# Two heads in each half of the array's rows for scores and maxima, values of two tiles in one run

## The edit

Scores and maxima of attentions two and three now contract 64 rows at a time: a half of the rows holds two heads, and the two halves are two matmuls placed in different halves of the array, each into a PSUM bank of its own. `q1` has two copies instead of four, and attention three has its own `q3` and `mx3`. The slots of 32 rows are turned by 25 (`AT_SHIFT`), so that the shift's row is the first of a slot; the shift is then a plain transpose, of which ScalarE copies one row per head instead of 32. `probs` has three buffers instead of two, and values are run for two tiles of a group together (`due`). The units are spread anew: maxima in pairs, rooms 44 and 18 instead of 48 and 21, most maxima of attention two in the first phase, and shifts two steps after their last maximum.

```diff
-ROOM0, ROOM1 = 48, 21
-TURNS0 = (3, 4, 1, 0, 2, 3, 4, 1)
-TURNS1 = (3, 4, 3, 4)
+ROOM0, ROOM1, LAG = 44, 18, 2
+TURNS0, TURNS1 = (1, 0, 2), (4,)
...
+                (pairs if len(units) == 2 else single).append(units)
...
+        for i, units in enumerate(pairs):
+            (within[3] if i < 2 else behind).extend(units)
...
-    rest = [(0, early), (19, late), (19, more)]
+    early, more = maxima(0, new, 1), []
+    for g in range(G1 - 1):
+        units = maxima(1, n, g)
+        for j, k in enumerate(keys[g + 1]):
+            units.insert(3 * j + 2, k)
+        more += units
+    rest = [(0, keys[0]), (0, early), (3, more)]
...
-    queues = [(0, more), (4, maxima(1, n, 2)), (17, maxima(1, n, 3)), (28, maxima(0, ahead, 0))]
+    queues = [(2, more), (3, maxima(1, n, 3)), (25, maxima(0, ahead, 0))]
...
+def due():
+    out, waiting = [], []
+    for tile, _, _ in STEPS:
+        if not tile:
+            n = len(waiting)
+        elif len(waiting) == 2:
+            n = 2 if waiting[0][:3] == waiting[1][:3] else 1
+        else:
+            n = len(waiting) if waiting and waiting[0][3] == (1 if waiting[0][0] == "s3" else C - 1) else 0
+        out.append(waiting[:n])
+        waiting = waiting[n:] + ([tile] if tile else [])
...
-        q1 = sb("q1", [128, G1, 4, T], F32R)
+        q1 = sb("q1", [128, G1, 2, T], F32R)
+        q3 = sb("q3", [128, G1, 2, T], F32R)
-        probs = sb("probs", [128, 2, 4 * T])
+        probs = sb("probs", [128, 3, 4 * T])
+        mx3 = sb("mx3", [128, QT, 128])
...
-                    ins = mm(st[0:n, k % 3, :], k1[:, g, OFF[c]:OFF[c] + n], q1[:, g, hs, :], start=True, stop=True)
+            def scores(tile):
...
+                if k >= 2:
+                    e.wait_ge(p_ready, k - 1)
...
+                for half in range(2):
+                    r = slice(64 * half, 64 * half + 64)
+                    mm(st[0:n, (k + half) % 3, 0:w], kk[r, g, keys], qq[r, g, :, qs], start=layer == "s1", stop=True,
+                       tile_position=(64 * half, 0)).then_inc(st_ready, 1)
...
-                        mm(o, q1[:, g, h, qs], k1[:, g, cols], start=True, stop=True).then_inc(ring_ready, 1)
+                    o = ring(u), ring(("max1", m, g, i + 1))
+                    for half in range(2):
+                        r = slice(64 * half, 64 * half + 64)
+                        mm(o[half][:, 0:MXW[part]], q1[r, g, block, qs], k1[r, g, cols], start=True, stop=True,
+                           tile_position=(64 * half, 0)).then_inc(ring_ready, 1)
...
                 elif kind in ("shift1", "shift3"):
                     e.wait_ge(negmax_ready, NEG_AT[kind[5], m, u[2]])
-                    for q in range(QT):
-                        mm(o[:, q * 128:(q + 1) * 128], mx1[:, q, :], ident[:, :], start=(q == 0), stop=False, skip_group_check=True)
-                    for j in range(4):
-                        ins = mm(o, ident_r[:, :], q1[:, u[2], j, :], start=False, stop=(j == 3), skip_group_check=True)
-                    ins.then_inc(ring_ready, 1)
+                    turn(u, mx1 if kind == "shift1" else mx3)
...
-                if behind:
-                    values(behind)
-                behind = tile
+                for t in done:
+                    values(t)
...
-                if half == 0 and s >= 2:
-                    e.wait_ge(av_done, s - 1)
+                if half == 0 and s >= 3:
+                    e.wait_ge(av_done, s - 2)
```

More of the change, by code:

```diff
@@ L77, in spread @@
     out, owed = [], 0
-    for t, here in enumerate(events):
+    events = events + [[] for _ in range(LAG)]
+    for t, here in enumerate(events[:-LAG]):
         owed += sum(WEIGHT.get(u[0], 0) for u in here)
-        filled = []
+        single, pairs = [], []
         for first, queue in queues:
-            while t >= first and queue and owed + WEIGHT[queue[0][0]] <= room:
-                owed += WEIGHT[queue[0][0]]
-                filled.append(queue.pop(0))
-        owed = max(0, owed - room)
[L86 to L89, removed]
+            while t >= first and queue and owed + WEIGHT[queue[0][0][0]] <= room:
+                owed += sum(WEIGHT[u[0]] for u in queue[0])
+                units = queue.pop(0)
+                (pairs if len(units) == 2 else single).append(units)
+                if units[-1][3:] == (31,) and units[-1][::2] != ("max0", 1):
+                    events[t + LAG].append(("shift" + units[-1][0][3], *units[-1][1:3]))
+        owed = max(0, owed - room)
+        within, behind = ([], [], [], []), []
+        for (u,), at in zip(single, sorted(turns[i % len(turns)] for i in range(len(single)))):
+            (behind if at == 4 else within[at]).append(u)
+        for i, units in enumerate(pairs):
+            (within[3] if i < 2 else behind).extend(units)
+        out.append((within, here + behind))
+    return out, events[-LAG:]
 def maxima(layer, m, g):
-    return [(f"max{layer}", m, g, i) for i in range(32)] if 0 <= m < B else []
+    units = [(f"max{layer}", m, g, i) for i in range(32)] if 0 <= m < B else []
+    return [units[i:i + 2] for i in range(0, len(units), 2)] if layer == 1 else [[u] for u in units]
 NOWHERE = ([], [], [], [])
@@ L147, in first_phase, with second_phase @@
             steps += [(("s3", last, t - 13, c), NOWHERE, []) for c in range(2)]
-    assert not early and not late
-    return steps, more
-def second_phase(n, more):
+    assert not early and not any(u[0][0] == "k1" for u in more)
+    return steps, more, carried
+def second_phase(n, more, carried):
     last, new, ahead = n - 1, n + 1, n + 2
-    ev = [[] for _ in range(L1T)]
+    ev = carried + [[] for _ in range(L1T - len(carried))]
     ev[0] += [("av0", new, 1)]
@@ L164, in second_phase @@
     ev[16] += [("xnT2", new)]
-    for i, t in enumerate((17, 17, 18, 18)):
+    for i, t in enumerate((2, 3, 5, 7)):
         ev[t] += [("ctx", ahead, i)]
@@ L168, in second_phase @@
     ev[19] += [("lnXb", ahead)]
-    ev[23] += [("xnT0", ahead)]
+    ev[21] += [("xnT0", ahead)]
     for i in range(4):
-        ev[24 + i] += [("q0", ahead, i)]
+        ev[(22, 23, 25, 27)[i]] += [("q0", ahead, i)]
     for c in range(C):
-        ev[20 + 2 * c] += [("v0", ahead, c)]
+        ev[11 + 3 * c] += [("v0", ahead, c)]
     ev[30] += [("mask", new)]
[L175 to L181, removed]
+    ev[33] += [("lnC", last)]
+    ev[35] += [("lnCb", last)]
+    ev[38] += [("xnT4", last)]
+    ev[39] += [("router", last)]
+    ev[41] += [("gap", last)]
+    ev[43] += [("choose", last)]
     for g in range(G1 - 1):
-        ev[C * g + C - 2] += [("shift1", n, g + 1)]
         ev[C * g + C] += [("av1", 1, n, g)]
@@ L187, in second_phase @@
     ev = [[u for u in here if real(u)] for here in ev]
-    queues = [(0, more), (4, maxima(1, n, 2)), (17, maxima(1, n, 3)), (28, maxima(0, ahead, 0))]
-    ev = spread(ev, queues, ROOM1, TURNS1)
+    queues = [(2, more), (3, maxima(1, n, 3)), (25, maxima(0, ahead, 0))]
+    ev, carried = spread(ev, queues, ROOM1, TURNS1)
     assert not any(queue for _, queue in queues)
-    out = [(("s1", n, t // C, t % C) if 0 <= n < B else None, *ev[t]) for t in range(L1T)]
-    return out
+    return [(("s1", n, t // C, t % C) if 0 <= n < B else None, *ev[t]) for t in range(L1T)], carried
 def program():
-    steps = prologue()
+    steps, carried = prologue(), []
     for n in range(-1, B + 1):
-        first, more = first_phase(n)
-        steps += first + second_phase(n, more)
+        first, more, carried = first_phase(n, carried)
+        second, carried = second_phase(n, more, carried)
+        steps += first + second
     return steps
@@ L207 @@
 SEQ = {tile: s for s, tile in enumerate(TILES)}
-HALVES = [1 if tile[0] == "s3" and tile[3] == 1 else 2 for tile in TILES]
-FIRST = [sum(HALVES[:s]) for s in range(len(TILES))]
+FIRST = [2 * s for s in range(len(TILES))]
+def due():
[9 more added lines that the diff above has]
+        waiting = waiting[n:] + ([tile] if tile else [])
+    assert not waiting
+    return out
+FLUSH = due()
+LAST_READ = {}
+for _m in range(B):
+    LAST_READ["diag1", _m] = FIRST[SEQ["s1", _m, G1 - 1, C - 1]] + 2
+    LAST_READ["diag3", _m] = FIRST[SEQ["s3", _m, G1 - 1, 1]] + 2
 BY_ACT = ("v0", "v1", "xnT0", "xnT1", "xnT2", "xnT3", "xnT4", "attT1", "attT3", "q1", "q3", "k3",
@@ L243 @@
 SHIFT0 = [u for u in PIECES if u[0] == "shift0"]
-SHIFT13 = [u for u in PIECES if u[0] in ("shift1", "shift3")]
+SHIFT1, SHIFT3 = ([u for u in PIECES if u[0] == kind] for kind in ("shift1", "shift3"))
 PLACE = {u: i for i, u in enumerate(PIECES)}
+_seen = set()
+for _tile, _inside, _behind in STEPS:
+    assert not _tile or _tile[3] or ("shift" + _tile[0][1], *_tile[1:3]) in _seen, _tile
+    _seen.update(sum(_inside, []) + _behind)
 for _u in PIECES:
@@ L248 @@
     assert _u[0] != "max1" or _u[2:] not in ((1, 31), (2, 31), (3, 31)) or PLACE[_u] > PLACE["shift1", _u[1], _u[2] - 1], _u
-NEG = [u for u in PIECES if (u[0] in ("max0", "max1") and u[3] == 31) or (u[0] == "max3" and u[3] == 2)]
```

(55 more changed lines are left out.)

242 lines of the change are left out of this document (124 added, 118 removed).

## The program it belongs to

```python
# attention one: 8 heads of 64        x = x + xattn0(layernorm(x), ctx)
# low-rank + ternary feed-forward     x = x + ffn0(layernorm(x))
# attention two: 16 heads of 8, keys masked by a length
q = split_heads(queries @ Wq); k = split_heads(keys @ Wk); v = split_heads(values @ Wv)
scores = jnp.einsum('bhqd,bhkd->bhqk', q, k) / jnp.sqrt(jnp.float32(hd))
mask = jnp.arange(skv)[None, None, None, :] < valid_lens[:, None, None, None]
scores = jnp.where(mask, scores, NEG)
out = jnp.einsum('bhqk,bhkd->bhqd', jax.nn.softmax(scores, axis=-1), v)
# attention three: 16 heads of 8, causal, 256 keys; then a mixture of 8 experts
att = jnp.einsum('bhqd,bhkd->bhqk', q, k) / jnp.sqrt(jnp.float32(hd))
att = jax.nn.softmax(jnp.where(causal, att, -jnp.inf), axis=-1)
x = x + _attention(_layernorm(x, ln1_g, ln1_b), ...)
x = x + _token_moe(_layernorm(x, ln2_g, ln2_b), ...)
```

## Where the time went without the edit

| | before |
|---|---|
| median of 3 runs | 4858.66 us |
| profiled execution, its own time | 4853.97 us |
| its span in the trace | 4851.9 us |
| TensorE matmul busy | 4526.9 us (93%) |
| TensorE weight load busy | 2898.0 us (60%) |
| VectorE busy | 2946.3 us (61%) |
| ScalarE busy | 2659.3 us (55%) |
| GpSimd busy | 1233.7 us (25%) |
| granted TensorE clock, mean | 0.985 |

### One profiled run, no edit

How to read it: one execution, slowest core, us unless ns; L and a number is a source line. 1 busy time by engine, 2 the same in 40 slices (tenths; PEclk the granted TensorE clock), 3 DMA queues, 4 the chain that set the end, 5 groups by cost and what they waited for, 6 DMA issues and landing times. The chain is left out here.

```text
span 4851.9 us, 73358 instructions
## 1 busy us (share of the span) xinstructions
PE 4526.9 (93%) x27826; PEld 2898.0 (60%) x27826; DVE 2946.3 (61%) x5886; ACT 2659.3 (55%) x5172; POOL 1233.7 (25%) x1118
## 2 busy tenths in 40 slices
PE   6899999999999999999999999999999999896999
PEld 4565656565656556565656565565656565444777
DVE  5356574756666565647566665656575666364776
ACT  2346465555555464655555554646555555655777
POOL 3341404232322414041323223140413232000000
PEclk9999999999999999999999999999999999987999
DMA  1000000000000000000000000000000000001000
GB/s 45 2 8 2 8 3 2 7 4 8 4 8 4 8 4 8 3 5 5 4 8 4 8 4 8 4 8 3 6 3 4 8 3 1 3 3 46 18 15 12
DMA packets 22782, 37.87 MB, mean 8 GB/s; under 512 B 2514, under 2 KB 17522, under 8 KB 22450
## 3 DMA queue, kind: packets, MB, share of 16 engines
q1 hardware_dynamic: 20018, 27.09, 1.6%
q0 software_dynamic: 1344, 4.20, 0.3%
q10 hardware_dynamic: 1088, 2.10, 0.1%
HBM read 27.09 MB, written 6.29 MB: 7 GB/s over the span
## 5 line engine op out<-in xcount | busy, mean ns | idle before, releaser
L916 ACT ACTIVATE probs<-st 123x512 f32<-123x512 f32 (+2 forms) x2688 | 1507.1, 602 | 1090.2 <-PE st L662 669.0
L1171 DVE TENSOR_REDUCE mpart<-rg 128x1 f32<-128x400 f32 (+1 forms) x3072 | 1613.9, 570 | 386.7 <-PE rg L762 219.5
L531 POOL TENSOR_TENSOR prob_sum<-prob_sum,probs 123x1024 f32<-123x1024 f32 (+1 forms) x384 | 932.2, 2428 | 1111.4 <-ACT probs L916 1084.5
L762 PE MATMUL rg<-k,q 128*128 128x400 f32 (+1 forms) x2048 | 736.6, 405 | 102.8 <-POOL q L568 33.7
L762 PEld LDWEIGHTS rg<-k,q 128*128 128x128 f32 x2048 | 381.9, 191 | 378.8 <-DVE mpart L1171 125.5
L666 PE MATMUL st<-q,k 128*123 128x512 f32 (+1 forms) x1664 | 544.0, 407 | 1.4 <-ACT q L996 1.1
L703 PE MATMUL av<-probs,v 123*9 123x256 f32 (+1 forms) x6656 | 515.9, 381 | 0.0
L698 PE MATMUL av<-probs,v 123*64 123x256 f32 (+1 forms) x3328 | 450.7, 392 | 0.0
L657 PE MATMUL st<-q_hi,ctx_hi 128*123 128x512 f32 (+1 forms) x832 | 396.6, 477 | 6.7 <-DVE neg_shift L1190 6.7
L760 PE MATMUL rg<-ctx_hi,q_hi 128*128 128x400 f32 (+1 forms) x1024 | 394.9, 414 | 5.8 <-ACT v L953 3.0
L553 POOL TENSOR_TENSOR veps<-mv,eps 128x2 f32<-128x2 f32 x96 | 18.9, 197 | 1394.3 <-DVE mv L1092 1392.9
(11 more groups left out here) (237 smaller groups left out, 6876.8 us busy)
## 6 DMA issues: line engine op xcount, KB each, us to landing
scratch<-in_ctx SPq DMA_DIRECT2D x16, 799.5 KB
x_in<-in_x SPq DMA_DIRECT2D x16, 128.0 KB, 2.1
h_keep<-xnT_h SPq DMA_DIRECT2D x16, 128.0 KB, 1.7
x_keep<-xr SPq DMA_DIRECT2D x16, 128.0 KB, 1.8
h_raw<-h_keep SPq DMA_DIRECT2D x8, 256.0 KB, 2.8
w_raw<-in_w ACTq DMA_DIRECT2D x4, 512.0 KB, 8.2
w_raw<-in_w POOLq DMA_DIRECT2D x4, 512.0 KB, 11.9
acc<-x_keep SPq DMA_DIRECT2D x8, 256.0 KB, 2.7
```

Source lines behind the costliest of these rows:

```text
L531: e.tensor_tensor(prob_sum[0:n, g, :], prob_sum[0:n, g, :], probs[0:n, s % 2, :], ALU.add).then_inc(sum_done, 1)
L762: mm(o, q1[:, g, h, qs], k1[:, g, cols], start=True, stop=True).then_inc(ring_ready, 1)
L916: e.activation(probs[0:n, s % 2, half * 512:(half + 1) * 512], st[0:n, k % 3, :], ACT.Exp, scale=SCALE0 if layer == "s0" else SCALE1).then ...
L1171: e.tensor_reduce(held[:, hq, part:part + 1], bank[:, 0:MXW[part]], AX.X, ALU.max).then_inc(ring_dve, 1)
```

## Timing with the edit

The kernel now needs 11.4% more time.

The changed kernel takes 5411.66 us (median; 5399.09 to 5426.83) against 4858.38 us on the same chip: ratio 1.114, 95% interval 1.1111 to 1.117. It is 553 us slower.

The account below looks back on a forecast made before the run. TensorE was taken as the bound. Savings of 518 us, less 100 us for waiting pairs and a 30 us allowance, gave net 388 us: 4859 - 388 = 4471, predicted as 4470 us, with 4360 to 4630 holding it 8 times in 10.

Parts of the forecast that it names:

- The first step: Whole kernel: removed TensorE time comes off the end until a wait for VectorE or ScalarE appears; TensorE busy 248.47 of 260 us.
- 478 us of columns: TensorE savings: attention two's scores 191 us and maxima 184 us, shift turns' additions 59 us, attention three 44 us.
- the price of waits: Paired maxima take two of three ring banks: a third of 1024 pairs waits 0.3 us for VectorE, 100 us given back.
- Runs of values for two tiles: Attention two's values: half as many runs save up to 86 us of idling ahead of weight loads, 40 us taken.
- An allowance of 30 us: Given back: 30 us for scores waiting for the previous tile's exponential and for changes between array shapes.
- The strongest way to the other side: Row halves don't overlap, only 59 us saved; some 1860 score and maxima pairs each lose 0.1 us: 4985 us; slower: 0.05.

Follow-up runs that it names:

- run 5154: The changed kernel with the values of one tile per run, one tile behind, as in the kernel before: 5154.07 us (ratio 1.0616).

## Review

### Why the prediction was wrong

The main cause of the 553 us: the change made TensorE wait. Its maxima come in pairs that take two of the ring's three banks and stand bunched at the end of a step, and the values of two tiles in one run leave every second step without work to hide the waits. TensorE's idle time went from 325 to 901 us. With the maxima put back to single units of full rows the kernel took 5097 us, with one tile's values per run 5154 us, and with both 4981 us: 430 of the 553 us came back, and the idle time fell to 413 us. In front of the maxima TensorE waited 10 us for VectorE's reductions before, 364 us in the changed kernel and 5 us with single units. (A single unit of full rows holds the sum of two heads' products, so that kernel leaves out the separate maximum of each head; its matmuls are as many. With full rows in place of row halves alone, and the pairs kept, 92 us came back.)

Point by point:

- The first step was that TensorE time that is removed comes off the end until a wait appears. The removal itself was sized well: 478 us of columns (518 less the 40 for runs of values) were forecast, and the records show 458 us less. The kernel had been bound by TensorE (93% busy), and the prediction took that for a margin. It held only because single units were spread so finely that VectorE's reductions lay under other matmuls. The change spent this spreading.
- The second was the price of waits: a third of 1024 pairs waiting 0.3 us each, 100 us. This is the step that failed, and the largest miss of the sum: TensorE's idle time rose by 576 us. The number was nearly right: 382 pairs followed a pair directly. The wait was not: 313.4 us of idle time in front of them, 0.82 us each, because one bank is free and the second that the pair needs is free only after a whole reduction. Keeping the pairs apart gave back only 66 us, so it is not the adjacency alone: pairs that stand alone waited too, which the sum had at nothing. Cutting each reduction to a quarter of its columns took 224 us off the changed kernel and 47 us off the kernel before.
- Runs of values for two tiles were credited with 40 us, out of 172.7 us that weight loads had idled ahead of them. In the trace weight loads run beside matmuls, and the matmuls of attention two's values had 0.0 us of idle time in front of them, so the 172.7 us are not idle time of the matmuls. Undoing the runs gave 258 us. The sign was wrong: the run saves changes of shape and costs the even filling of the steps, and scores that follow scores without values between wait for the exponential (78.1 us for attention two, 55.1 us for attention three's masks; with one tile per run 13.1 and 10.5 us).
- An allowance of 30 us was to cover the waits of the scores and the changes between array shapes. The changes of shape alone took 189 us more over 16 batches by a split of the matmul records (126 to 138 us by another count). With both causes above undone, scores contracted on all rows instead of in row halves made the kernel 72 us faster; maxima in pairs on all rows made the changed kernel 92 us faster. So row halves paid in neither of these two places: the two halves do run at the same time (their records start 3 ns apart), but in this order of work most pairs are entered from another shape and left to another. Measured from start to start, less the columns' own time, a 64-row pair costs 0.10 us (behind 512 columns) to 0.19 us (behind 400 columns) on entering and 0.21 us on leaving (medians of the records at the full clock), and its columns save 0.21 us (512) or 0.17 us (400). In its place a full-row matmul takes 0.02 us over its columns in front of another full-row matmul and 0.11 us in front of values, so a pair loses least where values follow. That shape changes are the whole of the 72 and 92 us is not shown, as time at 1.2 GHz fell in both runs too (by 94 and 244 us). The Trainium skill's page "TensorEngine Tiling (Array Packing)", section "Key Properties", says that changing the tiling mode drains the engine. The time that the records show on entering and leaving agrees with it.
- The clock was not in the prediction at all. TensorE spent 145 us at 1.2 GHz before and 668 us after. Between the first and the last score matmul of attention one these were 34 and 382 us, which by the same split added 195 us; in the last stretch before the experts (from that last matmul to the first of the experts) they were 96 and 275 us, which added 90 us at most (half of the difference). In one first phase (1075 to 1263 us) six stretches at 1.2 GHz began, each during or right behind a wait of 1.8 to 2.8 us or behind two or three waits of 0.6 to 1.25 us. Such waits were not always followed by one: of 46 waits over 1.5 us in the batches of the changed kernel 39 were, and of 18 in the kernel before 4, though most of these 18 lasted 2.2 us.
- The strongest way to the other side was named as row halves that don't overlap, 4985 us. They do run at the same time. Right in it was only that pairs can lose more than they save; the losses were others and larger.

What stays open: with both causes undone 123 us remain over the kernel before. Full-row scores took 72 us of it and the old division of the maxima between the phases 51 us, each alone; they were not run together, so that they add up is not shown. Of the 123 us, 40 lie in the last stretch before the experts (413 us, 373 us before), which no run singled out. Nor was any run made of the smaller edits alone: the shift as a plain transpose, the third `probs` buffer, the later shifts and the reciprocals that stay in their bank. Attention three's own pairs (85.4 us of idle time in front of its masks in the maxima, 51.5 us in the two groups before) were read from the trace only. How much of the half-clock time comes from the waits and how much from the thinner 64-row work is not settled: on full rows, with nearly the same waits, the pairs' kernel spent 424 us at 1.2 GHz in place of 668.

### What to carry to other kernels

An engine at 93% is a bound only as long as the others' work stays hidden under it; before counting removed columns as time, ask how many buffers a unit takes of its ring, how evenly units lie between other work, and how long the slower engine holds a buffer. Before splitting a matmul into a pair in two row halves, count entering and leaving its shape against what one pair saves; whether pairs pay in long runs of their own shape, no run here shows. A change that saves switches by making runs longer also makes the steps uneven, and should be tried by itself.

### What the runs showed of the hardware

- Entering and leaving a 64-row shape took 0.31 to 0.40 us over the columns together, more than the 0.21 us of columns that a pair of 512 saves. The Trainium skill's page "TensorEngine Tiling (Array Packing)", section "Theoretical Speedup", gives up to twice the speed for contractions of at most 64 rows. In the trace the gain is smaller: from a pair of 512 columns to a pair of maxima right behind it 0.33 us passed (median of 160 places), where two full-row matmuls take 0.46. The runs show the opposite for the kernel: 72 and 92 us faster without row halves.
- In the changed kernel a stretch at 1.2 GHz began during, or within 2 us behind, 39 of 46 waits of TensorE over 1.5 us, so that such a wait was paid twice; in the kernel before, 14 of 18 such waits, most of 2.2 us, had none behind them. No rule for the fall comes out of these runs.
- A reduction cut from 0.57 to 0.26 us let a pair behind a pair start 0.31 us sooner (0.89 us after it in place of 1.20): with three banks, two of them for each pair, TensorE ran at VectorE's pace there.
